# Six expert groups behind the edge stage instead of two, four of them summed with their gates as they come

### What is the reference?

```python
def _forward(x, edge_index, W_gat, ...):
    h = (x_flat @ W_gat).reshape(M, HEADS, NUM_EXPERTS)
    e = leaky_relu(a_src[src] + a_dst[dst])            # one per edge
    alpha = softmax of e over the edges of one dst
    agg = segment_sum(h[src] * alpha[:, :, None], dst) + b_gat
    scores = _layernorm(agg, gamma, beta).reshape(M, HEADS, NUM_EXPERTS).mean(1)
    topk_s, topk_i = top_k(scores, 2);  w = softmax(topk_s)
    for ei in range(NUM_EXPERTS):
        g = jnp.where(topk_i == ei, w, 0.0).sum(-1)
        hh = gelu(x @ W1[ei] + b1[ei])
        out = out + g[..., None] * (hh @ W2[ei] + b2[ei])
```

### What does the change do?

The packing stage has 24 groups instead of 26, and the moves of the lists are spread over one group less. Six groups stand beside edges (G_EDGE), and edges past the sixth pair are left to the second, long loop, which has 25 outer turns of ten pairs. Behind the edges stand six groups. Two are handled as before; the other four (DIRECT to NFG - 1) have their tokens and residual loaded ahead, and their results are not stored but summed at once with the gates, one expert after every second of the 32 stored sums. The last-key list is stored ahead of the fourth gather instead of behind it. GpSimd's queue, not ScalarE's, stores the sums.

```diff
-G_PACK, G_EDGE = 26, 8
+G_PACK, G_EDGE = 24, 6
-OUTER = 31
+OUTER = 25
 INNER = (EC // PAIR - G_EDGE) // OUTER
-    FIRST_AT, MOVE_AT, MOVE_END = 2, 4, 24
+    FIRST_AT, MOVE_AT, MOVE_END = 2, 4, 23
+    FIRST, DIRECT = G_PACK + G_EDGE, G_PACK + G_EDGE + 2
+    N_DIRECT = NFG - DIRECT
+    DIRECT_AT = 4
...
+            for i in range(N_DIRECT):
+                g = DIRECT + i
+                sp.dma_start(t_direct[i], tT_v[:, :, g * FT:(g + 1) * FT]).then_inc(direct_in, 16)
+                sp.dma_start(total_direct[i], x2_v[g]).then_inc(direct_in, 16)
             edge_loop(sp, body, group)
...
             for n in range(G_RING):
+                if n == G_RING - 1:
+                    pool.wait_ge(packed, 1)
+                    pool.dma_start(scr["last_keys"][:, 0:EC], last_key).then_inc(last_stored, 16)
                 gather(n, n)
-            pool.wait_ge(packed, 1)
-            pool.dma_start(scr["last_keys"][:, 0:EC], last_key).then_inc(last_stored, 16)
...
+            for n in range(DIRECT):
+                store_total(n)
+                if n >= DIRECT_AT and (n - DIRECT_AT) % 8 == 7:
+                    store_direct((n - DIRECT_AT) // 8)
+            store_direct(N_DIRECT - 1)
...
-            for e in range(1, NX):
-                hide(second, e, 1)
-                output(second, e - 1)
-            output(second, NX - 1)
+            for g in range(FIRST, NFG):
+                for e in range(2 if g == FIRST else 1, NX):
+                    hide(g, e, g % 2)
+                    output(g, e - 1)
+                if g < NFG - 1:
+                    hide(g + 1, 0, (g + 1) % 2)
+                output(g, NX - 1)
...
+            def gated(sums, rows, g, e):
+                for t in range(FG):
+                    step(dve.scalar_tensor_tensor(
+                        out=sums[:, t, :], in0=rows[:, t, :], scalar=gates[:, g * FG + t, e:e + 1],
+                        in1=sums[:, t, :], op0=ALU.mult, op1=ALU.add), lag=FG - 1)
+            def sum_direct(g, e):
...
+                dve.wait_ge(y_done, 2 + g * NX + e + 1)
+                dve.tensor_tensor(y[e % 2][:, :, :], y_ps[e % 2][:, :, :],
+                                  b2_row[:, e, None, :].to_broadcast([P, FG, C]), ALU.add).then_inc(y_taken, 1)
+                dve.wait_ge(y_taken, 2 + g * NX + e + 1)
+                gated(total_direct[g - DIRECT], y[e % 2], g, e)
+                step.wait()
+                if e == NX - 1:
+                    dve.sem_inc(direct_ok, 1)
+            for n in range(DIRECT):
+                r = n % RING
+                dve.wait_ge(sum_in[r], 32 * (n // RING) + 32)
                 for e in range(NX):
-                    for t in range(FG):
-                        step(dve.scalar_tensor_tensor(
-                            out=total[r][:, t, :], in0=y_all[r][:, e, t, :], scalar=gates[:, g * FG + t, e:e + 1],
-                            in1=total[r][:, t, :], op0=ALU.mult, op1=ALU.add), lag=FG - 1)
+                    gated(total[r], y_all[r][:, e, :, :], n, e)
                 step.wait()
                 dve.sem_inc(total_ok, 1)
+                if n % 2 == 1:
+                    if n < DIRECT_AT:
+                        take_output(second, 2 + n // 2)
+                    else:
+                        k = (n - DIRECT_AT) // 2
+                        sum_direct(DIRECT + k // NX, k % NX)
+            for k in range((DIRECT - DIRECT_AT) // 2, N_DIRECT * NX):
+                sum_direct(DIRECT + k // NX, k % NX)
```

More of the change, by code:

```diff
@@ L1195, in combine @@
         gates, at = carve(words, at, NTILE, NX)
+        t_direct, total_direct = [], []
+        for i in range(N_DIRECT):
+            view, at = carve(words, at, CC, FT)
+            t_direct.append(view)
+            view, at = carve(words, at, FG, C)
+            total_direct.append(view)
         assert at <= 3 * EC // 2
@@ L1260, in combine @@
         limit_ok = s.sem("limit_ok")
-        limit_all = s.sem("limit_all")
         wide_ok = s.sem("wide_ok")
@@ L1265, in combine @@
         peak_ok = s.sem("peak_ok")
-        peak_all = s.sem("peak_all")
+        reduced = s.sem("reduced")
         table_ok = s.sem("table_ok")
@@ L1293, in combine @@
         kept_ok = s.sem("kept_ok")
-        most_ok = s.sem("most_ok")
         packed = s.sem("packed")
@@ L1302, in combine @@
         out_stored = [s.sem(f"out_stored{i}") for i in range(RING)]
+        direct_in = s.sem("direct_in")
+        direct_ok = s.sem("direct_ok")
+        direct_out = s.sem("direct_out")
         x2_v = scr["x2"].rearrange("(g t p) c -> g p t c", t=FG, p=P)
@@ L1398, in _ @@
             sp.wait_ge(last_stored, 16)
+            tT_v = scr["tT"].rearrange("(m p) n -> p m n", p=P)
+            for i in range(N_DIRECT):
+                g = DIRECT + i
+                sp.dma_start(t_direct[i], tT_v[:, :, g * FT:(g + 1) * FT]).then_inc(direct_in, 16)
+                sp.dma_start(total_direct[i], x2_v[g]).then_inc(direct_in, 16)
             edge_loop(sp, body, group)
@@ L1406, in load_sum @@
                 sp.dma_start(total[r][:, :, :], x2_v[g]).then_inc(sum_in[r], 16)
[L1408 to L1418, removed]
+            load_group(FIRST + 1, (FIRST + 1) % 2)
+            sp.wait_ge(evac_ok, 1)
+            for n in range(RING):
+                load_sum(n)
+            for e in range(NX):
+                store_output(FIRST, e)
+            store_output(FIRST + 1, 0)
+            store_output(FIRST + 1, 1)
+            load_sum(RING)
+            store_output(FIRST + 1, 2)
+            load_sum(RING + 1)
+            load_sum(RING + 2)
+            store_output(FIRST + 1, 3)
+            for n in range(RING + 3, FIRST):
+                load_sum(n)
             for i in range(2):
-                sp.wait_ge(y_stored[i], 16 + 16 * NFG * NX // 2)
-            for n in range(RING, NFG):
+                sp.wait_ge(y_stored[i], 16 + 16 * DIRECT * NX // 2)
+            for n in range(FIRST, DIRECT):
                 load_sum(n)
@@ L1428, in _ @@
             pool.wait_ge(peak_ok, 1)
-            pool.partition_all_reduce(peak[:, :], peak[:, :], P, REDUCE_MAX).then_inc(peak_all, 1)
+            pool.partition_all_reduce(peak[:, :], peak[:, :], P, REDUCE_MAX).then_inc(reduced, 1)
             pool.wait_ge(limit_ok, 1)
-            pool.partition_all_reduce(limits[:, 0:1], limits[:, 0:1], P, REDUCE_MAX).then_inc(limit_all, 1)
+            pool.partition_all_reduce(limits[:, 0:1], limits[:, 0:1], P, REDUCE_MAX).then_inc(reduced, 1)
             pool.wait_ge(kept_ok, 1)
-            pool.partition_all_reduce(most_kept[:, :], kept[:, 2:3], P, REDUCE_MAX).then_inc(most_ok, 1)
+            pool.partition_all_reduce(most_kept[:, :], kept[:, 2:3], P, REDUCE_MAX).then_inc(reduced, 1)
             pool.wait_ge(near_packed, 1)
@@ L1464, in _, with store_total, store_direct @@
             edge_loop(pool, body, ahead=G_RING // 2)
+            def store_total(n):
+                pool.wait_ge(total_ok, n + 1)
+                pool.dma_start(out_v[n], total[n % RING][:, :, :]).then_inc(out_stored[n % RING], 16)
+            def store_direct(i):
+                pool.wait_ge(direct_ok, i + 1)
+                pool.dma_start(out_v[DIRECT + i], total_direct[i]).then_inc(direct_out, 16)
+            for n in range(DIRECT):
[3 more added lines that the diff above has]
+            store_direct(N_DIRECT - 1)
+            for r in range(RING):
+                pool.wait_ge(out_stored[r], 16 * len(range(r, DIRECT, RING)))
+            pool.wait_ge(direct_out, 16 * N_DIRECT)
         @block.scalar
@@ L1509, in _ @@
             for e in range(1, NX):
-                gelu(NFG - 2, e)
-            gelu(NFG - 1, 0)
-            gelu(NFG - 1, 1)
+                gelu(FIRST, e)
+            gelu(FIRST + 1, 0)
             act.wait_ge(root_in, 1)
             act.activation(small[2][:, :], small[1][:, :], ACT.Sqrt, bias=eps[:, :]).then_inc(root_out, 1)
-            gelu(NFG - 1, 2)
-            gelu(NFG - 1, 3)
+            for e in range(1, NX):
+                gelu(FIRST + 1, e)
             act.wait_ge(root_in, 2)
             act.activation(gates[:, :, :], score[:, :, :], ACT.Exp).then_inc(root_out, 1)
[L1519 to L1523, removed]
+            for g in range(DIRECT, NFG):
+                for e in range(NX):
+                    gelu(g, e)
         @block.tensor
@@ L1531, in hide @@
             def hide(g, e, slot):
-                if e == 0:
+                tokens = tT[slot]
+                if isinstance(g, int) and g >= DIRECT:
+                    tokens = t_direct[g - DIRECT]
+                    pe.wait_ge(direct_in, 2 * 16 * N_DIRECT)
+                elif e == 0:
                     pe.wait_ge(t_in[slot], 8 * g + 16 - 8 * slot)
@@ L1541, in hide @@
                             last = pe.matmul(h_ps[:, h, c, :], w1[:, k, e, (2 * h + c) * P:(2 * h + c + 1) * P],
-                                             tT[slot][:, k, :], start=(k == 0), stop=(k == CC - 1))
```

(31 more changed lines are left out.)

### What did one profiled run look like?

The page is one execution under the profiler, slowest core; times in us unless marked ns, Lnnn a source line. Parts: engine busy times, 40 slices in busy tenths (PEclk is TensorE's granted clock), DMA queues, the critical chain, the costliest instruction groups (busy, mean ns, idle before and its releaser), DMA issues. The chain is left out here.

```text
span 5592.7 us, 135243 instructions
## 1 busy us (share of the span) xinstructions
PE 4981.6 (89%) x44780; PEld 4149.8 (74%) x44780; DVE 4993.2 (89%) x10202; ACT 3325.5 (59%) x6416; POOL 1237.6 (22%) x1347
## 2 busy tenths in 40 slices
PE   6857999999999999999999989999789997899980
PEld 4536888888888888888888876666668886666670
DVE  7867999999999999999999989999499883899858
ACT  4537999999999999999999960000112222111110
POOL 0001020020110211102111111110000297688700
PEclk9988999999999999999999999999899999999995
DMA  4442223123222222222222112222411212111129
GB/s 135 137 132 79 67 77 95 64 74 94 77 72 83 78 76 89 76 68 94 69 81 83 61 53 92 94 94 82 132 38 47 80 49 74 22 23 22 25 86 351
DMA packets 337649, 464.79 MB, mean 83 GB/s; under 512 B 137680, under 2 KB 262224, under 8 KB 318304
## 3 DMA queue, kind: packets, MB, share of 16 engines
q1 hardware_dynamic: 275520, 384.95, 20.9%
q0 software_dynamic: 26176, 40.45, 3.6%
q10 hardware_dynamic: 35808, 37.59, 1.9%
HBM read 339.26 MB, written 123.63 MB: 83 GB/s over the span
## 5 line engine op out<-in xcount | busy, mean ns | idle before, releaser
L677 PE MATMUL att_turn<-att_ident,att_prob 128*128 128x128 f32 x10368 | 1782.4, 281 | 87.8 <-DVE att_pair L769 87.7
L753 DVE CUSTOM_DVE_ANT_0 att_prob<-att_score,att_mask 128x768 f32<-128x768 f32 x1728 | 1634.7, 946 | 80.7 <-PE att_score L664 35.4
L709 ACT ACTIVATE att_prob<-att_prob,att_neg_max 128x768 f32<-128x768 f32 x1728 | 1631.6, 945 | 80.4 <-DVE att_neg_max L762 58.2
L720 ACT ACTIVATE att_pair<-att_turn 128x384 f16<-128x384 f32 (+1 forms) x3456 | 1519.7, 496 | 28.5 <-PE att_turn L677 27.3
L769 DVE SCALAR_TENSOR_TENSOR att_pair<-att_turn,att_pair 128x384 f16<-128x384 f32 x2688 | 1400.9, 551 | 16.8 <-ACT att_pair L720 8.3
L677 PEld LDWEIGHTS att_turn<-att_ident,att_prob 128*128 128x128 f32 x10368 | 1159.1, 141 | 344.9 <-DVE att_pair L769 133.4
L646 PE MATMUL att_out_ps<-att_v,att_pair 128*128 128x65 f16 x16128 | 894.1, 193 | 21.5 <-POOL att_v L607 21.5
L664 PE MATMUL att_score<-att_k,att_q 128*128 128x512 f16 (+1 forms) x3456 | 850.9, 328 | 49.9 <-DMA att_k<-scr_k_parts 41.9
L646 PEld LDWEIGHTS att_out_ps<-att_v,att_pair 128*128 128x128 f16 x16128 | 825.3, 97 | 50.2 <-POOL att_v L607 21.8
L1484 ACT ACTIVATE gat_hidden<-gat_h_ps,gat_b 128x256 f32<-128x256 f32 x576 | 241.1, 470 | 983.7 <-PE gat_h_ps L1541 983.7
L640 PE MATMUL att_out_ps<-att_v_whole,att_pair 128*128 128x33 f32 x4608 | 580.2, 264 | 0.0
(11 more groups left out here) (234 smaller groups left out, 4462.0 us busy)
## 6 DMA issues: line engine op xcount, KB each, us to landing
att_mask<-in_mask SPq DMA_DIRECT2D x144, 1152.0 KB, 5.1
scr_y<-gat_y SPq DMA_DIRECT2D x144, 256.0 KB
gat_list_space<-scr_y SPq DMA_DIRECT2D x36, 1024.0 KB, 11.7
att_q<-scr_q_parts SPq DMA_DIRECT2D x384, 48.0 KB
att_k<-scr_k_parts SPq DMA_DIRECT2D x64, 288.0 KB
mix_win<-scr_v_pad SPq DMA_DIRECT2D x25, 576.0 KB, 4.2
mix_att<-scr_att_rows SPq DMA_DIRECT2D x25, 384.0 KB, 3.2
qkv_x_in<-in_x POOLq DMA_DIRECT2D x24, 384.0 KB, 5.8
```

The lines of the kernel that those rows point to most:

```text
L677: last = pe.transpose(turn_ps[tj % T_RING][:, t * P:(t + 1) * P], prob[tb][:, t, tj * P:(tj + 1) * P], ident[:, :])
L709: act.activation(span, span, ACT.Exp, bias=neg_max[b % 2][:, t:t + 1], scale=-1.0)\
L720: act.activation(part[:, :], turn_ps[tj % T_RING][:, :GT], ACT.Identity, scale=P_SCALE)\
L753: dve.tensor_tensor_reduce(out=prob[b][:, t, part * KC:(part + 1) * KC], in0=score_ps[k % 2][:, :KC], in1=mask[t][:, part * KC:(part + 1) ...
```

### What were the times without the change?

| | us |
|---|---|
| median of 3 runs | 5602.45 (5600.67 to 5603.82) |
| the profiled execution, its own time | 5594.26 |
| its span | 5592.7 |
| TensorE busy | 4981.6 (89%) |
| VectorE busy | 4993.2 (89%) |
| ScalarE busy | 3325.5 (59%) |
| GpSimd busy | 1237.6 (22%) |
| POOL gat_g_dst L1450 and gat_g_src L1447 in the chain that ended last | 6% and 6% of the span |

### What was expected?

GpSimd's gathers were taken to bound the edges, with empty loop turns and end sums also setting the time. Terms -50 - 28 + 60 - 4 gave about -22 to -32 us of 5602; predicted 5573 us, range 5530 to 5615.

### Did it help?

Faster: a run takes 0.74% less time than it did.

| | before | after |
|---|---|---|
| median, us | 5602.80 (4 runs, 5600.67 to 5603.82) | 5560.74 (4 runs, 5559.57 to 5562.52) |
| ratio | | 0.9926, 95% interval 0.9914 to 0.9938 |
| span of the profiled execution | 5592.7 | 5559.7 |

What follows compares the result with a forecast made beforehand.

Steps and rivals of the forecast that it cites:

- the earlier store of the last-key list: Start of the edges: list ready 28 us earlier and stored ahead of the fourth gather; edges start some 60 us earlier.
- The size, 50 us earlier at the last edge tile: Edges: fifth gather some 50 us earlier, ten gathers still 528 us, so the last edge tile about 50 us earlier.
- the 40 us counted on: Fourth advance gather on GpSimd: its 32 indirect transfers were to take about 40 us undisturbed.
- A group of 28 us without edges: End of the edges: the whole group between last tile and the accumulator's closing product goes, saving 28 us.
- The long loop: End of the edges: seventh pair enters the loop; 24 empty outer turns and nine empty inner slots cost 60 us.
- the strongest way to a slower kernel: Long loop: each empty turn costs 5.10 us, 25 turns 128 us, time about 5640 us; slower given 0.19.
- The tail: Closing product to the end: 32 stored sums 104 us, 16 direct ones 30 us; 197 us in all, before 201.
- its 80.6 us for the last two gathers: Advance gathers on GpSimd: measured time of the last two, given for about 40 us per undisturbed gather.

### Why was the prediction right?

The kernel was forecast at 5573 us (5530 to 5615), faster by some 22 to 32 us; it took 5560.74 us, 42 us less.

- **Main cause: the earlier store of the last-key list.** The forecast had it that the edges wait for this list, that it would be stored ahead of the fourth gather, and that GpSimd's ten remaining gathers bound the edges, so that all of it moves forward. That held. VectorE's first edge operation came 48.1 us earlier, not 60: the list was packed 21.6 us earlier (by 4646.97 us, before by 4668.53), but its store waited for the end of the third gather, at 4694 us, only some 9 us earlier than before; the other 40 us are the fourth gather that it no longer waits for. With the store put back alone the changed kernel took 5590.57 us, 29.8 us more; with the store moved alone the kernel before took 5578.53 us, 25.0 us less of the 42. The trace shows how: before, GpSimd stood idle for 31.49 us between its fourth and its fifth gather; after the change for no longer than the 0.30 us between any two transfers.
- **The size, 50 us earlier at the last edge tile, came out at 48.9 us, but not for the reason given; that is luck.** The fifth gather was to start 50 us earlier and started 31.2 us earlier: there were only the 31.5 us of GpSimd's idle time to gain, and some 9 us by which the gathers ran earlier; these 9 us went into the fourth gather, which took 49 us, with VectorE's edges beginning underneath, and not the 40 us counted on. Two gains that were not forecast make up for it. Ten gathers up to the last issue took 521.1 us instead of 528.4, another 7.3 us; with the store alone moved in the kernel before they took 526.9 us, and with it put back in the changed kernel 527.6, so neither part does it by itself, and the cause stays open. The other 10.4 us come from the last tile: from the last transfer issued to the last edge product it was 50.7 us before and 40.4 us after. That tile has no expert group beside it any more. The runs bear this out: it is 50.4 us with the store alone moved in the kernel before, which leaves the group there, and 40.4 us with it put back in the changed kernel, which has none there.
- **A group of 28 us without edges was to go, and did.** It stood between the last tile and the closing product.
- **The long loop was put at 60 us and cost 42 us net.** From the last edge product to VectorE's copy of the accumulator it was 37.1 us before, 27.9 of them the group, and is 51.4 us after: 51.4 - (37.1 - 27.9) = 42.2 us. Skipping had been priced at 1.2 to 1.7 us a jump, the same for all jumps and from TensorE's gaps, with 5.10 us a turn as the strongest way to a slower kernel. With one outer turn instead of 25 the changed kernel took 5542.99 us: the 24 empty outer turns cost VectorE 0.91 us each. With one inner turn as well it took 5516.84 us: empty inner slots cost VectorE at least 2.7 us each. And it was not TensorE that left the loop last, as the forecast had it, but VectorE, 21 us behind the closing product. The empty turns and eight of the nine empty slots together are worth about 43 us, as much as the change gained.
- **The tail was put at 197 us and took 202.7 us** from VectorE's copy of the accumulator (before, 201.1). Gates did come about 7 us sooner after that copy (53.5 us, before 61.0; forecast 10), the 32 stored sums took the forecast 104 us, and the direct ones about 31 us with their biases and waits. What was left out is the end: from the end of the last sum to the end of the span it is 9.0 us, 8.6 of them behind the last store, which GpSimd issues; before it was 2.7 us, with ScalarE's queue issuing the stores. Whether the queue makes the difference was not tested. Measured from the closing product, as the forecast had it, the tail is 223.6 us, for VectorE is late from the loop.
- **That four groups are summed directly, underneath the stored sums,** leaves the tail about as long as it was, and the change depends on it: with all six groups stored and taken ahead of the sums the kernel took 5676.71 us, 116 us more, with the sums starting 116.1 us later.

By the traces -48.9 - 27.9 + 42.2 + 1.6 = -33.0 us, the difference of the two spans; the forecast had -50 - 28 + 60 - 4 = -22 us. The loop was set 18 us too dear and the tail 6 us too cheap, and the two misses partly cancel. That sum gives 5580 us; for the step down to 5573 us the forecast names no term, its way to slower adds up to 5648 us and not 5640, and its 80.6 us for the last two gathers leave out their first two transfers (83.1 us with them); none of the three changes the account. What stays open are the 9 us by which the profiled execution of before lay under its median.

### What carries over to other kernels?

When an engine that bounds a stage works ahead of it, look at what stands in its program order between the last piece ahead and the first piece of the stage: one store moved ahead of the last gather took away 31 us of idle time, and alone it brought 25.0 of the 42 us. A loop with a fixed number of turns and a test inside is not free when the turns are empty: price it on the engine with the slowest turn, and shape it so that the usual case does not enter it. Work that must follow a late result can run underneath the use of that result instead of ahead of it; here the four groups were consumed as they came, and ahead of the sums they cost 116 us.

### What did the runs show of the hardware?

An empty turn of a loop cost different amounts on different engines and at different nesting: an outer turn (a test that skips the inner loop, and the way back) 0.75 us on TensorE and 0.91 us on VectorE; an empty slot (a test that skips a whole edge body, with its share of the inner turns) at least 2.7 us on VectorE, while TensorE's gap fell by 10.85 - 6.34 = 4.5 us for eight of them, 0.56 us each. Why VectorE pays more for a slot was not tested.

The Trainium skill (Advanced Engine Details and Errata, Control Flow Timing) gives a branch about 51 ns and a compare with branch about 108 ns. An estimate from that page for 24 empty outer turns of one each would be 24 x 0.159 = 3.8 us; the runs showed 21.8 us on VectorE, and the measurement decides. The Trainium skill (Runtime: NRT & Kernel Launch, Instruction fetch mechanics) says that a taken branch out of the window of fetched instructions has to wait for a fetch. The runs here do not bear that out or refute it: an outer turn skips the bodies of both slots, and yet on VectorE it cost 0.91 us where a slot cost at least 2.7, while on TensorE the slot was the cheaper one (0.56 us, the turn 0.75). No run here shows the fetch itself.

GpSimd's indirect transfers took 0.94 us each with 0.30 us between them while VectorE did little; while VectorE packed the lists, many of them took 4 to 5 us, as the one at 4662.76 us before with 4.44 us. The fourth gather's 32 transfers took 39.7 us with VectorE nearly idle, both before and with the store put back alone, and 48.7 us in the changed kernel, where VectorE's first edge work runs at the same time. That VectorE's work slows them is read from this coincidence; no run changed that work alone.
